# Attention with the class key in columns, and norms and gates taken through the expert stage batch by batch

### What does this kernel compute?

```python
# B = 4 batches, SEQ = 1024 tokens and one class token, D = 64, E = 8 experts, H = 256
h = concat([cls_tok, embed(x)], axis=1)
n = layernorm(h)
Q, K, V = n @ Wq.T + bq, n @ Wk.T + bk, n @ Wv.T + bv
bias = sum(beta[i] * cos(2 * pi * |s - t| / period[i]) for i in (0, 1))
h = h + softmax(Q @ K.T / 8 + bias) @ V
f = layernorm(h)                                   # the second norm
top_w, top_i = top_k(f @ Wg + bg, 2)               # the gates
w = scatter(softmax(top_w), top_i)
h = h + sum(w[:, e] * (gelu(f @ W1[e] + b1[e]) @ W2[e] + b2[e]) for e in range(E))
```

### What does the change do?

The class key no longer makes rows of 512 columns. Its scores against all queries of a batch are taken tile by tile as single columns on 128 partitions, with both halves of the split numbers; the maximum is subtracted, ScalarE takes one exponential of 128x8, and the result is split into float16 parts, transposed by one matmul and multiplied with the class value spread by tile (`vsel`, made once by GpSimd). The two half maxima of a tile become separate turns, placed inside the score matmuls, one tile further ahead; loops over batches are unrolled. VectorE divides by the sum and adds to the tokens in one operation per tile, and GpSimd's addition is gone. The second norm of batch 0 and its gates stand beside the last attention batch, those of the others in the expert batch ahead of their own. Norms and weights are transposed as float16 parts. The gates' exponential becomes a power on GpSimd.

```diff
+            def class_key_scores(b, bank):
+                for i in range(TILES):
+                    for g, (KX, QX) in enumerate(((KA, QA), (KB, QB))):
+                        last = nc.tensor.matmul(ps[:, bank, i:i + 1], QX[:, b * SEQ + 128 * i:b * SEQ + 128 * i + 128], KX[:, CLS:CLS + 1],
+                                                start=(g == 0), stop=(g == 1))
+                return last
...
-                    for k in range(2):
-                        for g, (KX, QX) in enumerate(((KA, QA), (KB, QB))):
-                            last = nc.tensor.matmul(ps[0:1, 6 + k, :], KX[:, CLS:CLS + 1], QX[:, cols(b, 512 * k, 512)],
-                                                    start=(g == 0), stop=(g == 1))
-                        last.then_inc(side_full[k], 1)
...
+            def class_key_row_turn(b):
+                pe.wait_ge(ckey_lo, b + 1)
+                own(b, "key", 0)
+                nc.tensor.matmul(ps[0:CROWS, 6, 0:128], ckey16[:, :], ident16[:, :], start=True, stop=True).then_inc(side_full[0], 1)
...
             def class_values(b):
+                pe.wait_ge(side_free[0], side(b, "key", 0))
+                pe.wait_ge(vc_ready, 1)
+                for i in range(TILES):
+                    nc.tensor.matmul(sum_tile(i), ckeyT[:, :], vsel[:, i, :], start=False, stop=False, skip_group_check=True)
...
-                for i in range(TILES):
-                    nc.tensor.matmul(sum_tile(i), Pc[:, 128 * i:128 * i + 128], Vc[:, :],
-                                     start=False, stop=False, skip_group_check=True)
...
-            def attend(b, more):
-                turn(b, 11)
+            def attend(b):
+                more = b < B - 1
                 for t in range(TILES):
-                    turns = TURNS[t] if more else []
-                    for n in turns[0:-1]:
-                        turn(b + 1, n)
+                    halves = HALVES[t] if more else ()
+                    if t == 0:
+                        for h in halves[0:1]:
+                            tile_turn(b + 1, h)
+                        scores(b, 2, halves[1:])
                     values_high(b, t)
-                    for n in turns[-1:]:
-                        turn(b + 1, n)
-                    if not more and t < len(LAST_SIDE):
+                    if t == 1:
+                        class_key_row_turn(b)
+                    if t == CLASS_AT:
+                        class_values(b)
+                    if not more and t in LAST_SIDE:
                         beside(LAST_SIDE[t])
-                    if t + 2 < TILES:
-                        scores(b, t + 2)
+                    if 0 < t < TILES - 2:
+                        for h in halves[0:1]:
+                            tile_turn(b + 1, h)
+                        scores(b, t + 2, halves[1:2])
+                        for h in halves[2:]:
+                            tile_turn(b + 1, h)
+                    if more and t == TILES - 2:
+                        row_turn(b + 1)
                     if t > 0:
                         values_low(b, t - 1)
-                class_values(b)
+                    if more and t == TILES - 2:
+                        if b + 2 < B:
+                            class_key_turn(b + 2)
+                            tile_turn(b + 2, 0)
+                            tile_turn(b + 2, 1)
+                        first_scores(b + 1)
                 if more:
-                    first_scores(b + 1)
+                    scores(b + 1, 1)
                 values_low(b, TILES - 1)
...
-        LAST_SIDE = ("class scores", "T0", "T1", "T2", "G0", "class sums")
-        BEFORE = {1: ("W0",), 2: ("S0",), 3: ("W2",), 4: ("S1",), 5: ("G1",), 6: ("S2",), 7: ("W4",)}
-        AFTER = {2: ("W1",), 3: ("T3",), 4: ("T4",), 5: ("hidden",), 6: ("W3",), 7: ("S3", "outputs")}
+        LAST_SIDE = {2: "class rows", 3: "class scores", 5: "T0", 6: "class sums", 7: "G0"}
...
-                    last = nc.tensor.transpose(banks(6, 2)[0:D, 128 * i:128 * i + 128], normed2[:, c * TILES + i, :], ident32[:, :])
+                    last = nc.tensor.matmul(banks(6, 2)[:, 128 * i:128 * i + 128], nt16[:, i if c < B else TILES, :], ident16[:, :], start=True, stop=True)
...
-                    last = nc.tensor.transpose(banks(6, 2)[0:64, 128 * i:128 * i + 128],
-                                               wcur[:, c * TILES + i, :, :].rearrange("p g e -> p (g e)"), ident32[:, :])
+                    last = nc.tensor.matmul(banks(6, 2)[0:64, 128 * i:128 * i + 128],
+                                            wcur[:, c * TILES + i, :, :].rearrange("p g e -> p (g e)"), ident16[:, :], start=True, stop=True)
...
+            def beside_experts(b, u):
+                c = b + 1
+                if u % 2 == 0:
+                    pe.wait_ge(spread_copied, b * PAIRS + u // 2)
+                if u == 0:
+                    if c < B:
+                        transposed_norm(c)
...
+                elif u == 2:
+                    pe.wait_ge(sum_ready, b * (PAIRS - 1))
+                    fold_sum(b - 1)
+                    if c < B:
+                        gate(c)
...
+                elif u == 6:
+                    if c < B:
+                        transposed_weights(c)
...
             def normalise(b):
...
-                dve.wait_ge(attn_added, b + 1)
-                r = rden[:, :].rearrange("p (a i) -> p a i", a=2).unsqueeze(3).broadcast_to([128, 2, 4, D])
-                nc.vector.tensor_tensor(attn[:, :, :].rearrange("p (a i) d -> p a i d", a=2), sums[:, :, :, 0:D], r, ALU.mult).then_inc(acc_free, 1)
+                for i in range(TILES):
+                    tokens = h_tok[:, b * TILES + i, :]
+                    last = nc.vector.scalar_tensor_tensor(tokens, sums[:, i // 4, i % 4, 0:D], rden[:, i:i + 1], tokens, ALU.mult, ALU.add)
+                last.then_inc(acc_free, 1)
...
+            pool.wait_ge(v_hi, 1)
+            pool.wait_ge(ones_set, 5)
+            nc.gpsimd.tensor_copy(vch[:, :], Vc[:, :]).then_inc(vc_hi, 1)
...
+            nc.gpsimd.tensor_tensor(vsel[:, :, :], own_hi[:, :].unsqueeze(2).broadcast_to(by_tile),
+                                    vch[:, :].unsqueeze(1).broadcast_to(by_tile), ALU.mult).then_inc(vc_spread, 1)
...
+            nc.gpsimd.tensor_tensor(vsel[:, :, :], vsel[:, :, :], vsel_lo[:, :, :], ALU.add).then_inc(vc_ready, 1)
             first_rstd(1)
```

More of the change, by code:

```diff
@@ L280, in build, with side @@
         PART_RING, P_RING, SCORE_RING, HID_RING = 4, 2, 2, 8
-        USES = (12, 11)
-        def side(b, n, bank):
-            return b * USES[bank] + n - 9
+        ORDER = (("class", 0, 1, "key", 2, 3, 4, 5, 6, 7, "row"), (0, 1, 2, 3, 4, 5, 6, 7, "row"))
+        def side(b, what, bank):
+            if what == "key":
+                b += 1
+            if b == 0:
+                return 1
+            return 2 + (b - 1) * len(ORDER[bank]) + (ORDER[bank].index(what) if b < B else 0)
         PAIRS = E // 2
@@ L344, in diagonal, with gate_bank @@
             return t[:, :].rearrange("p (b r) -> p b r", b=B)[:, :, 0:4 * TILES:4]
+        def gate_bank(q):
+            return 7 if q else 6
         def g_part(k):
@@ L557, in row_of_maxima, with class_key, exponentials @@
                 for k in range(2):
-                    act.wait_ge(side_full[k], side(b, 10, k))
-                    bank = k if isinstance(b, int) and b == 0 else 6 + k
-                    nc.scalar.activation(QA[64:65, bass.ds(b * SEQ + 512 * k, 512)], ps[64:65, bank, :],
+                    act.wait_ge(side_full[k], side(b, "row", k))
+                    bank = 6 + k if b else k
+                    nc.scalar.activation(QA[64:65, b * SEQ + 512 * k:b * SEQ + 512 * k + 512], ps[64:65, bank, :],
                                          ACT.Copy).then_inc(side_free[k], 1)
-            def exponentials(b, first=False, last=False):
+            def class_key(b):
+                act.wait_ge(ckey_less, b + 1)
+                nc.scalar.activation(ckey[:, 1, :], ckey[:, 0, :], ACT.Exp).then_inc(ckey_exp, 1)
+            def exponentials(b):
                 for t in range(TILES):
@@ L568, in exponentials @@
                     nc.scalar.activation(Phi[:, t % PART_RING, :], banks(2 * (t % 2), 2), ACT.Exp).then_inc(phi_done, 1)
-                    if first and t == 0:
+                    if b == 0 and t == 0:
                         last_projection(0)
@@ L582, in exponentials @@
[L582 to L611, removed]
@@ new lines, in exponentials @@
+                    if t == TILES - 2 and b < B - 1:
+                        row_of_maxima(b + 1)
+                        class_key(b + 1)
+                    if t == TILES - 1 and b == B - 2:
+                        square(N2, 128, TILES)
+                    if t == 4 and b == B - 1:
+                        square(N2 + 1, 128, TILES)
+                    if b == B - 1 and t == 3:
+                        class_exponentials()
+                    if b == B - 1 and t == 5:
```

(238 more changed lines are left out.)

487 lines of the change are left out of this document (248 added, 239 removed).

### What does the profiler show before the change?

The page is one execution under the profiler, slowest core; times in us unless marked ns, Lnnn a source line. Parts: engine busy times, 40 slices in busy tenths (PEclk is TensorE's granted clock), DMA queues, the critical chain, the costliest instruction groups (busy, mean ns, idle before and its releaser), DMA issues. The chain is left out here.

```text
span 355.7 us, 6488 instructions
## 1 busy us (share of the span) xinstructions
PE 302.8 (85%) x2521; PEld 146.3 (41%) x2521; DVE 158.3 (45%) x254; ACT 206.2 (58%) x239; POOL 133.0 (37%) x85
## 2 busy tenths in 40 slices
PE   2889889833999979979967869879899999999994
PEld 2644233411466446446656713333342224224223
DVE  3172577725373586297378772182303112110313
ACT  1133535848576657567676457856356765675560
POOL 1001262582276678559594512022020420222041
PEclk9999999968599889899999989998999999999999
DMA  7999900000000000000000000000001001000101
GB/s 177 294 347 297 180 23 1 2 0 0 2 2 2 1 0 0 0 0 0 0 2 3 3 0 2 0 2 0 2 0 29 2 0 31 0 0 2 30 2 29
DMA packets 17750, 13.03 MB, mean 37 GB/s; under 512 B 7712, under 2 KB 17314, under 8 KB 17728
## 3 DMA queue, kind: packets, MB, share of 16 engines
q1 hardware_dynamic: 13108, 8.27, 10.2%
q10 hardware_dynamic: 4620, 4.45, 4.5%
HBM read 11.67 MB, written 1.05 MB: 36 GB/s over the span
## 5 line engine op out<-in xcount | busy, mean ns | idle before, releaser
L1106 POOL TENSOR_TENSOR xs<-xs 128x1024 f16<-128x1024 f32 x32 | 69.5, 2188 | 26.7 <-ACT xs L573 24.1
L1122 POOL TENSOR_TENSOR xs<-xs 128x1024 f32<-128x1024 f32 x11 | 26.0, 2364 | 106.5 <-DVE xs L1003 106.5
L645 ACT ACTIVATE xs<-ps,b_sb 128x1024 f32<-128x1024 f32 x32 | 33.9, 1110 | 26.9 <-PE ps L1528 26.7
L568 ACT ACTIVATE xs<-ps 128x1024 f16<-128x1024 f32 x32 | 32.5, 1017 | 25.4 <-PE ps L1348 24.9
L1003 DVE TENSOR_TENSOR xs<-ps,xs 128x512 f32<-128x512 f32 x30 | 19.3, 685 | 58.2 <-PE ps L1545 44.3
L1525 PE MATMUL ps<-FA,WA 128*128 128x512 f16 x128 | 34.3, 389 | 2.7 <-ACT xs L645 2.7
L830 DVE TENSOR_REDUCE mpart<-ps 128x1 f32<-128x512 f32 x48 | 30.7, 683 | 10.7 <-PE ps L1320 10.2
L1152 PE MATMUL ps<-xs,G 128*64 128x512 f32 (+1 forms) x160 | 32.3, 538 | 0.9 <-DVE G L689 0.9
L573 ACT ACTIVATE xs<-ps 128x1024 f32<-128x1024 f32 x32 | 32.5, 1015 | 0.0
L1545 PE MATMUL ps<-xs,w_sb 128*64 128x512 f32 x128 | 32.3, 628 | 0.0
L1348 PE MATMUL ps<-QA,KA 128*128 (+1 forms) x64 | 21.4, 420 | 6.7 <-ACT QA L560 6.7
(11 more groups left out here) (219 smaller groups left out, 552.0 us busy)
## 6 DMA issues: line engine op xcount, KB each, us to landing
xs<-x_dram ACTq DMA_DIRECT2D x3, 1024.0 KB, 15.8
xs<-x_dram SPq DMA_DIRECT2D x3, 1024.0 KB, 19.3
w1f<-w_dram SPq DMA_DIRECT2D x2, 512.0 KB, 15.6
out_dram<-h_tok SPq DMA_DIRECT2D x3, 256.0 KB
wf_sb<-wf_dram SPq DMA_DIRECT2D x1, 630.0 KB
xs<-x_dram SPq DMA_DIRECT2D x1, 576.0 KB, 9.4
xs<-x_dram ACTq DMA_DIRECT2D x1, 576.0 KB, 10.6
KA<-ktab_dram SPq DMA_DIRECT2D x4, 128.0 KB, 11.9
```

Source lines behind the costliest of these rows:

```text
L568: nc.scalar.activation(Phi[:, t % PART_RING, :], banks(2 * (t % 2), 2), ACT.Exp).then_inc(phi_done, 1)
L645: nc.scalar.activation(hid(x), banks(2 * (x % 2), 2), ACT.Gelu, bias=b1_sb[:, n:n + 1], scale=1.0 / WSCALE).then_inc(gelu_done, 1)
L1106: nc.gpsimd.tensor_tensor(Plo[:, t % PART_RING, :], P32[:, t % P_RING, :], Phi[:, t % PART_RING, :], ALU.subtract).then_inc(plo_done, 1)
L1122: nc.gpsimd.tensor_tensor(esum, esum, eterm, ALU.add).then_inc(sum_ready, 1)
```

### How long did it take before?

| | |
|---|---|
| median of 3 runs | 363.14 us (356.17 to 364.11) |
| the profiled execution: its own time | 357.53 us |
| the profiled execution: its span | 355.7 us |
| its mean granted TensorE clock | 0.952 |
| TensorE busy | 302.8 us, 85% |
| ScalarE busy | 206.2 us, 58% |
| VectorE busy | 158.3 us, 45% |
| GpSimd busy | 133.0 us, 37% |

### Faster or slower?

New time over old: 0.9429, so faster.

The kernel after takes 335.18 us (median of 4 runs, 333.51 to 335.6) against 359.65 us before (4 runs, 355.18 to 364.11): a ratio of 0.9429, with an interval of 0.9375 to 0.9483. Two of the four runs before, 363.14 and 364.11 us, are slow ones and the ratio leaves them out, which puts the gain at some 20 us, while the two profiled executions, 357.53 and 333.51 us with spans of 355.7 and 331.7 us, are both fast and differ by 24.0.

A forecast was written before the change was run, and what follows sets the result against it. TensorE was taken to bound the kernel where the change acts. Terms of minus 9, 6, 3 and 6 us sum to minus 24, from the profiled 357.5 to 333.5; allowing for new waits, forecast 335 us, between 323 and 349.

The forecast's parts named there:

- The rival that the order of turns carries the gain: Attention: the order of TensorE's turns sets its time; restoring the old order gives back 8 us or more; no chance given.
- TensorE bounds attention: Where the change acts: TensorE is the bound, busy 80 to 90% or more through most of attention.
- The class key gives 9 us: Attention: float32 value matmuls (8.0 us) and score rows (2.7 plus 2.6) become float16 columns of about 4 us: minus 9.
- Two norm transposes leave the last attention batch, 6 us: Last attention batch: two of three norm transposes move away; group of 3.2 us work behind 4.6 us idle: minus 6 us.
- Even slots, a normalise without GpSimd and maxima ahead give 3 us from the waits between batches: Attention, between batches: even slots, no GpSimd addition in the normalise and earlier maxima take about 3 us from the waits.
- The experts give 6 us: First expert batch: 13 us excess from side jobs; float16 and the lead cut it, jobs return later: minus 6 us.
- the forecast's other side: Gate chain and GpSimd's class values stall TensorE, 6 us per expert batch, 5 at start: near 362 us; slower 0.04.

### Why the total came out as forecast, and which steps of the forecast missed

The main cause of the measured outcome, 359.65 to 335.18 us, is that TensorE's work for the class token's rows left attention. With the rows of 512 columns and the float32 products alone left out of the kernel before, the run fell from 359.41 to 346.04 us: 13.4 us, more than any other part that was left out or put back. In batch 1 TensorE's busy time fell by 6.9 us there and the batch by 6.1; two row reductions on VectorE and two exponentials on ScalarE went too, and their share is not shown. In each middle batch the class key itself cost TensorE 5.0 us before and at most 1.7 us as columns. The exact share of the columns is not shown, as no run changed them alone. An estimate is about 10 us: of the 13.4 us, some 0.7 us a batch (1.7 us less the 1.0 us of columns that had stayed) and 0.6 us for the class query's rows come back in the kernel after. Of two kernels in the old order and without norms in the middle of attention, the one with columns, the new division and unrolled loops took 5.8 us less for the first three batches than the one with rows, though it waited 4.1 us for the division there.

The second cause is the second norm on VectorE: with the norms of two batches left out, the kernel before took 353.49 us, 5.9 us less. The order of turns keeps what these two give: with the old order put back, the kernel after took 340.47 us, 5.3 us more, 4.7 us of it waits for the division by the sum, which in the kernel before had been hidden behind the class key's rows (0.2 us). A part of both causes came through the clock: the middle batches had a mean granted clock of 0.89 and 0.94 before and 1.00 after, which is some 4.9 us of TensorE's full-speed time (an estimate: 29.5 x 0.11 + 28.1 x 0.06).

The rival that the order of turns carries the gain fell: with the class token's rows and the two norms both left out, the kernel before, in its old order and with its loops, ran the middle batches in 22.3 us each, against 21.2 and 21.7 us after and 29.5 and 28.1 before. TensorE's idle time there was all but 0.4 us waits for other engines, so unrolling the loops is no large part either.

- *TensorE bounds attention.* Right. In batch 1 before it was busy for 26.4 of 29.5 us, and work taken from it came off the time. After, it is busy for 18.7 of 21.2 us and GpSimd for 16.8, and pieces of GpSimd's subtraction stand in the chain of waits with 10% of the span, so the next gain in these batches needs both.
- *The class key gives 9 us.* Right in mechanism, and near the estimate of 10 us; that is in part luck. The 13.3 us of work came from the products of all four batches but the score rows of only three, without the rows of the class query (1.5 us in two batches). The 4 us for the columns came from no row: at most 1.7 us a batch and 0.61 us for the eight matmuls of the class query's rows at the end were measured, some 7 us, and 1.1 us a batch of that stood in the kernel before too.
- *Two norm transposes leave the last attention batch, 6 us.* Too large: the group named for it had 3.2 us of work and 4.6 us of idle time, of which two thirds are 5.2 us. That batch went from 32.0 to 27.8 us, 4.2 us: 2.2 us of busy time and 1.9 us of idle time. The runs that kept the old side jobs in place stayed at 31.8 to 32.4 us, and the kernel after in the old order took 26.7. A part was lost to the clock, whose mean in this batch fell from 0.99 to 0.88: a pair of 512-column matmuls took 0.59 us at 168.51 us and, behind an idle stretch, 1.06 us at 171.30.
- *Even slots, a normalise without GpSimd and maxima ahead give 3 us from the waits between batches.* This is the step that failed. It looked for a gain in the waits between batches, where the kernel before lost only 2.0 us for the row of maxima and 0.2 us for the division, while the old order would have cost the new kernel 5.3 us. And it had nothing on the second norms that leave VectorE in the middle batches, which cost the kernel before 5.9 us. There the wait was inside the batch: the centring took 2.56 us, TensorE stood for 1.81 us behind it, and then ran at the lower clock for some 3 us (0.53 from 128 to 131 us). The Trainium skill, "TensorE: Matmul & The Clock Gate", section "What's actually happening", says that the clock is gated down by default and that activity releases it; the trace agrees, with pairs of 512-column matmuls of 0.59 us before that idle stretch, 1.06 us after it and 0.59 us again from 132.71 us, the levels of 2.4 and 1.2 GHz.
- *The experts give 6 us.* It rested on 13 us that side jobs cost the first batch, with 87 hidden matmuls counted behind 258 us; there are 84, which makes it 11.4. The first batch gave 11.8 us (41.4 to 29.6), and the jobs that moved cost the later ones 3.1 and 4.8 us: 3.9 us net. In the last batch TensorE waits 2.2 us for the class token's expert outputs, which stood in the first batch before.
- *The start.* The sum had nothing for it, and the first exponential comes 3.0 us later. Before, the first column scores waited 0.8 us; after, they wait for the low parts of the keys too, 2.5 us, and the four matmuls behind take 1.97 us in place of 1.08. The wait is paid twice: behind it the granted clock is 0.51 from 43.5 to 50 us, where the kernel before had 1.00. The kernel after in the old order had this too (0.60), and the three kernels built on the one before had not. Part is scatter: in the kernels built on the one before, the first exponential fell between 80.9 and 82.7 us. GpSimd's class values, which the forecast's other side feared here, end at 33.2 us, 11 us ahead of the root that they might have delayed.

In spans attention gave 23.1 us where 18 were forecast, the experts 3.9 where 6 were, and the start took 3.0 where nothing was: the errors cancel in the total of 24.0, which is luck.

### What carries over to other kernels?

A row on one partition takes TensorE as long as a full tile: the shortest matmul of 512 columns took 0.377 us with one row out and 0.376 us with 128. Turned into columns on 128 partitions, the class key's work took about a third here (1.7 us in place of 5.0 a batch). Work that is taken away can uncover a wait that it hid, so look at what stood beside it. Before an operation of VectorE is put between reductions that TensorE waits for, ask what GpSimd does at that moment: its price in the trace can be over three times its price alone (2.56 against 0.69 us here), and a wait on TensorE may be paid a second time in its clock. A gain that is summed from terms should be checked stretch by stretch, since the total can be right with terms that are not.

### What did the runs show of the hardware?

An operation of VectorE with two inputs in SBUF waited for GpSimd's subtraction to end. In the kernel after, subtracting the maxima on 128x8 numbers took 1.41 us. VectorE's row:

```profile
109.80 1.41 DVE L867 TENSOR_TENSOR ckey<-mpart,mneg 128x8 f32<-128x8 f32 x1
...
113.55 0.17 DVE L875 TENSOR_TENSOR ckey<-ckey 128x8 f16<-128x8 f32 x1
```

and GpSimd's:

```profile
109.07 2.12 POOL L1183 TENSOR_TENSOR xs<-xs 128x1024 f16<-128x1024 f32 x1
113.60 4.21 POOL L1183 TENSOR_TENSOR xs<-xs 128x1024 f16<-128x1024 f32 x2 [2.41 <-ACT xs L592]
```

The first ends at 111.21 us, GpSimd's subtraction at 111.19; an operation of the same shape, begun while GpSimd was idle until 113.60 us, took 0.17 us. The centring of 128x512 numbers took 2.56 us beside GpSimd in the kernel before, and 0.69 us in the kernel after where GpSimd was idle (at 155.00 us), while a reduction of 128x512 from SBUF, begun at 156.47 us in the kernel after, took its usual 0.69 us inside a subtraction of GpSimd from 156.00 to 158.14 us. The Trainium skill, "SBUF — State Buffer", section "Who interferes with whom", states that an instruction of VectorE with two SBUF inputs contends with one of GpSimd that reads SBUF, and that the second to issue is blocked until the first ends, while a reduction does not contend; these rows agree.
